# A two-layer decoder on eight cores: order of work at the end of the gathered attention and at the opening of the experts' half

## What was changed

Seven moves of instructions. In the attention: the first-half projections of tiles 0 to 2 (chunk 0) leave their place ahead of the last values; tile 0's goes behind the last values, tile 1's behind the last turn of the sums, tile 2's behind the turn of the attended rows, and tile 3's directly ahead of its second half. VectorE makes low parts 0 to 2 after key tiles 0 to 2 of the last group, and 3 and 4 ahead of the last division, which leaves one behind it. In the experts' opening: ScalarE writes the high part first, then plain, then square; the low part waits for the plain form; both low parts of VectorE come ahead of the gate; TensorE projects expert 0 of unit 0 ahead of the first logits and expert 1 ahead of the second logits, and the order of the banks follows.

```diff
@@ VectorE, the attention's loop over groups g and key tiles t
                         rest(pieces)
-                weights_low(range(3))
+                        if g == NG - 1 and t < 3:
+                            weights_low(range(t, t + 1))
+                weights_low(range(3, 5))
                 divide(b, NG - 1)
-                weights_low(range(3, len(w_pieces)))
+                weights_low(range(5, len(w_pieces)))
@@ TensorE, the same loop
-                            if n == 2 and t == 3 and g == NG - 1:
-                                for i in range(NT - 1):
-                                    project_attended(b, i, (0,))
                             next(pieces, None)
                         rest(pieces)
                 add_values(b, NG - 1, NT - 1)
+                project_attended(b, 0, (0,))
                 turn_back(NG - 1)
@@ TensorE, start
                 if b is not None:
-                    project_attended(b, NT - 1, (0,))
+                    project_attended(b, 1, (0,))
                     read(b, ("outs", NG - 1))
                     rest(turn(b, "aT", attended, range(1, DC)))
+                    project_attended(b, 2, (0,))
                     for i in range(NT):
-                        project_attended(b, i, (1,))
+                        project_attended(b, i, range(DC) if i == NT - 1 else (1,))
@@ experts_half: the plan of the banks
         fill("nT", 0, 0)
         fill("nT", 0, 1)
+        plan_qkv(0, range(1))
         fill("logit", 0, 0)
-        plan_qkv(0, range(1))
+        plan_qkv(0, range(1, 2))
         fill("logit", 0, 1)
-        plan_qkv(0, range(1, E_))
+        plan_qkv(0, range(2, E_))
@@ ScalarE, the three forms
-                    for what, dst, func, ready in (("plain", ft[u], ACT.Identity, plain_ready[u]),
-                                                   ("square", sq[u], ACT.Square, sq_ready[u]),
-                                                   ("high", nT[u][0], ACT.Identity, None)):
+                    for dst, func, done in ((nT[u][0], ACT.Identity, None), (ft[u], ACT.Identity, plain_ready[u].sem),
+                                            (sq[u], ACT.Square, f.read)):
@@ VectorE, low_part
-                    f = plan[("nT", k, u)]
-                    dve.wait_ge(f.read, f.at(p))
+                    dve.wait_ge(plain_ready[u].sem, plain_ready[u].at(p, k + 1))
@@ VectorE, the opening
                 low_part(0, 0)
+                low_part(0, 1)
                 gather(0, 0)
                 dve.wait_ge(consts, CONSTS)
                 rest(gating(0, 0))
-                low_part(0, 1)
                 gather(0, 1)
                 project(0, range(2))
@@ TensorE, logits: the square's wait
-                    pe.wait_ge(sq_ready[u].sem, sq_ready[u].at(p, k + 1))
+                    read(("nT", k, u))
@@ TensorE, the opening
                 turn(0, 0)
                 turn(0, 1)
+                pe.wait_ge(nT_ready[0].sem, nT_ready[0].at(p, 1))
+                project(0, range(1))
                 pe.wait_ge(consts, 2)
                 logits(0, 0)
-                pe.wait_ge(nT_ready[0].sem, nT_ready[0].at(p, 1))
-                project(0, range(1))
+                project(0, range(1, 2))
                 logits(0, 1)
-                project(0, range(1, E_))
+                project(0, range(2, E_))
```

More of the change, by code:

```diff
@@ L1322, in experts_half @@
         plain_ready = signals("plain_ready", 2)
-        sq_ready = signals("sq_ready", 2)
         nT_ready = signals("nT_low_ready", 2)
@@ L1420, in normed @@
                 def normed(k, u):
-                    for what, dst, func, ready in (("plain", ft[u], ACT.Identity, plain_ready[u]),
-                                                   ("square", sq[u], ACT.Square, sq_ready[u]),
-                                                   ("high", nT[u][0], ACT.Identity, None)):
-                        f = plan[("nT", k, u)]
-                        if what == "plain":
-                            act.wait_ge(f.full, f.at(p))
+                    f = plan[("nT", k, u)]
+                    act.wait_ge(f.full, f.at(p))
+                    for dst, func, done in ((nT[u][0], ACT.Identity, None), (ft[u], ACT.Identity, plain_ready[u].sem),
+                                            (sq[u], ACT.Square, f.read)):
                         for c in range(DC):
@@ L1431, in normed @@
                                                  bias=ln_b[k][:, c:c + 1])
[L1432 to L1435, removed]
+                        if done is not None:
+                            ins.then_inc(done, 1)
                 def gate(k, u):
```

## The computation

```
# layer 0, gathered cross attention: 64 given context tokens for each query, 16 heads of 16
scores = einsum('bqhd,bqkhd->bqkh', q, k) * SCALE
attn   = softmax(scores, axis=2)
out    = einsum('bqkh,bqkhd->bqhd', attn, v).reshape(b, nq, d) @ W_out.T
x      = layernorm(x + out)
# layer 0, attention with gated experts (8 of them, model width 256, head width 128)
n1 = layernorm(x) * ln1_w + ln1_b
rw = gating(n1, smha_sim, smha_gates)        # softmax over the experts that pass, normalised n1 @ sim
q, k, v = sum over e of rw[e] * (n1 @ proj[e])
```

## The kernel as it stood

| what | value |
|---|---|
| median of 3 runs | 406.39 us |
| the profiled execution's own time | 407.7 us |
| its span on the slowest core (core 7) | 405.9 us |
| spans of the 8 cores | 392.3 to 405.9 us |
| TensorE busy | 325.5 us (80%) |
| VectorE busy | 293.1 us (72%) |
| ScalarE busy | 144.2 us (36%) |
| GpSimd busy | 68.8 us (17%) |

### One profiled run, no edit

The page is one execution under the profiler, slowest core; times in us unless marked ns, Lnnn a source line. Parts: engine busy times, 40 slices in busy tenths (PEclk is TensorE's granted clock), DMA queues, the critical chain, the costliest instruction groups (busy, mean ns, idle before and its releaser), DMA issues. The chain is left out here.

```text
span 405.9 us, 4837 instructions; the slowest of 8 cores (392.3 to 405.9 us)
## 1 busy us (share of the span) xinstructions
PE 325.5 (80%) x1540; PEld 223.6 (55%) x1540; DVE 293.1 (72%) x883; ACT 144.2 (36%) x290; POOL 68.8 (17%) x86
## 2 busy tenths in 40 slices
PE   0487797899999889839999999598986869588813
PEld 0246485343333333329999756598985658355602
DVE  1599645799998956784686588759889687683562
ACT  0302252044535665104224222366453222554200
POOL 7212300000000000030265401134000001420020
PEclk9869565555555755775799999899998596955756
DMA  7707487000403000005045101640000000000000
GB/s 118 219 2 109 48 113 148 0 2 0 107 0 105 2 2 0 0 14 195 0 111 156 46 2 29 165 140 2 0 2 0 2 0 0 0 2 0 1 0 26
DMA packets 24913, 18.98 MB, mean 47 GB/s; under 512 B 6616, under 2 KB 22552, under 8 KB 24888
## 3 DMA queue, kind: packets, MB, share of 16 engines
q1 hardware_dynamic: 23336, 18.25, 19.4%
q10 hardware_dynamic: 1552, 0.42, 0.8%
HBM read 15.13 MB, written 0.26 MB: 38 GB/s over the span
## 5 line engine op out<-in xcount | busy, mean ns | idle before, releaser
L858 DVE SCALAR_TENSOR_TENSOR probs<-e,cntT 128x512 f32<-128x512 f32 x64 | 42.4, 682 | 8.0 <-ACT e L638 8.0
L833 DVE CUSTOM_DVE_ANT_0 bank<-bank,mask 128x512 f32<-128x512 f32 x64 | 43.4, 697 | 3.3 <-PE bank L1076 3.3
L638 ACT ACTIVATE e<-bank 128x512 f32<-128x512 f32 x64 | 34.2, 596 | 25.2 <-PE bank L1089 23.6
L1076 PE MATMUL bank<-k_stack,q_stack 48*128 48x512 f32 x64 | 40.7, 716 | 2.2 <-DVE mx L833 2.2
L1089 PE MATMUL bank<-q_stack,k_stack 50*128 50x512 f32 x64 | 37.8, 684 | 2.3 <-ACT e L638 2.2
L1089 PEld LDWEIGHTS bank<-q_stack,k_stack 50*128 50x128 f32 x64 | 16.9, 293 | 31.0 <-issue 19.9
L1100 PE MATMUL bank<-probs,v 128*32 128x512 f32 x128 | 29.4, 1011 | 0.7 <-DVE probs L858 0.7
L1076 PEld LDWEIGHTS bank<-k_stack,q_stack 48*128 48x128 f32 x64 | 17.9, 301 | 16.8 <-DVE mx L833 12.0
L1845 PE MATMUL bank<-e_w_high,wqkv_high 128*128 128x256 f32 x64 | 19.2, 300 | 9.2 <-DVE wqkv_low L1668 9.1
L511 POOL TENSOR_TENSOR rstd<-ve,neg_half 128x4 f32<-128x4 f32 x2 | 2.1, 1054 | 132.8 <-DVE ve L704 132.8
L1845 PE MATMUL bank<-wqkv_high,e_nT_high 128*128 128x384 f32 x64 | 23.8, 372 | 0.0
(11 more groups left out here) (372 smaller groups left out, 776.0 us busy)
## 6 DMA issues: line engine op xcount, KB each, us to landing
room<-in_L_ffn_w_dram SPq DMA_DIRECT2D x8, 512.0 KB, 3.7
q_stack<-wqkv_high SPq DMA_DIRECT2D x12, 128.0 KB, 5.5
k_stack<-wqkv_high SPq DMA_DIRECT2D x8, 128.0 KB, 5.7
room<-in_L_ffn_k_proj_dram SPq DMA_DIRECT2D x2, 512.0 KB, 4.9
m_fw_raw<-in_L_ffn_o_proj_dram SPq DMA_DIRECT2D x1, 1024.0 KB, 5.3
m_fw_raw<-in_L_attn_w2T_dram SPq DMA_DIRECT2D x1, 1024.0 KB
ft<-in_xT_dram SPq DMA_DIRECT2D x1, 512.0 KB, 8.7
x<-in_x_dram SPq DMA_DIRECT2D x1, 512.0 KB, 12.7
```

The lines of the kernel that those rows point to most:

```text
L638: act.activation(e[:, k % AHEAD, :], f.ap[:, :], ACT.Exp).then_inc(f.read, 1)
L833: dve.tensor_tensor_reduce(f.ap[:, :], f.ap[:, :], mask[:, i, :], 1.0, TINY, ALU.add, ALU.max, mx[:, i, hd:hd + 1]).then_inc(f.read, 1)
L858: dve.scalar_tensor_tensor(out=probs[:, k % (2 * HG), :], in0=e[:, k % AHEAD, :], scalar=1.0, in1=cntT[:, t, :], op0=ALU.min, op1=ALU.mult ...
L1076: pe.matmul(f.ap[:, :], stack["q"][g][0:3 * HD, hd % HG, i * P:(i + 1) * P], stack["k"][g][0:3 * HD, hd % HG, :], start=True, stop=True).t ...
```

## Expected

The prediction took a chain through both engines to bound the attention's end, and TensorE to bound the experts' opening. Its terms, -3.2 + 1.5 = -1.7 us, gave 404.7 us, range 402.0 to 407.6.

## Timing with the edit

New time over old: 1.016, so slower.

| what | before | after |
|---|---|---|
| median time | 405.58 us (4 runs, 404.66 to 406.84) | 414.05 us (4 runs, 409.52 to 414.36) |
| the profiled execution's span, slowest core | 405.9 us | 412.2 us |
| spans of its 8 cores | 392.3 to 405.9 us | 391.7 to 412.2 us |
| TensorE busy, slowest core | 325.5 us | 326.8 us |
| VectorE busy, slowest core | 293.1 us | 295.4 us |

The ratio is 1.016, with a 95% interval of 1.0109 to 1.0211: slower, where 404.7 us was forecast. TensorE's busy time grew by only 1.3 us and hides the loss: on the slowest core it fell by 3.5 us ahead of the experts' opening and grew by 4.3 us behind it, up to the last gelu, with the same instructions.

What follows compares the result with a forecast made beforehand.

Steps and rivals of the forecast that it cites:

- the attention's end: Last values to residual: values start up to 2.9 us sooner, fewer low parts give about 1 us; together 3.2 us gained.
- the feared half-clock case: Attention's end: TensorE stays at half clock there, so the gain is about 2.3 us, or 1.5 in the slower case.
- The opening's schedule: Experts' opening: projections begin near 184.5 us instead of 186.4, with 3.4 us of logits behind them instead of in the gap.
- the banks nearly sufficient: Experts' opening: the gate's result comes later, but the banks just about cover it; no time was added.
- the stage's loss: Experts' opening: bound by TensorE, the stage ends 184.5 + 3.4 - 186.35, about 1.5 us later.
- a gap at its head: Experts' opening: the clock rises inside this stage, and a gap at its start may put the rise off; no size given.
- The slower side that the forecast named: Attention's end at half clock gains only 1.5 us, opening without a free bank loses 3.5: 408.4 us; slower by over 0.5%: 0.14.

## Afterwards

### Why the forecast of 404.7 us was wrong

The main cause of the slower time is that the experts' half runs more of its matmuls at half clock, in two places: between the opening (the first turn of the experts' block) and the rise of the clock to full, 23.0 us instead of 17.9 on the slowest core, and in the feed-forward stage, 10.2 us instead of 3.4. On that core the span grew by 6.3 us: the opening came 2.0 us sooner (3.3 us gained at the attention's end, and 1.3 lost ahead of it, where the cores of the kernel before differ by 7.7 us among themselves), the stage of the projections behind it took 3.0 us more, the feed-forward stage 3.9 more, and the rest 1.4 more. With only the attention's part of the change the kernel took 402.54 us (ratio 0.985, 0.9774 to 0.9926); with only the experts' part it took 414.24 us (1.0169, 1.0111 to 1.0228); with both, 414.05 us.

**The attention's end was read rightly.** The forecast took 3.2 us off between the last values and the opening, since six projection matmuls (2.93 us) no longer held up the values and two low parts left the path. It measured 3.28 us on the slowest core, and 2.8 on average over the eight. The clock had risen to full on every core 9.8 us or more ahead of the opening, so the feared half-clock case did not come.

**The opening's schedule was read rightly, its clock was not.** The forecast had the first projection near 3.8 us behind the opening (it was 3.8), the logits as work that no longer fills the wait, and the banks nearly sufficient: the changed kernel shows one wait for a bank of about 1 us on two cores of eight, the two whose clock rose first. From that it put the stage's loss at 1.5 us. It saw that the rise of the clock lies in this stage and that a gap at its head might put it off, but priced this at nothing. That is the term that failed. On the slowest core the stage took 3.0 us more: 1.5 us of it is more idle time of TensorE, 1.90 instead of 0.35 us at the head, as the forecast had it, and the other 1.5 us is the same work at half clock for longer. The stage from the opening to the last projection grew from 43.8 to 47.9 us (by core) to 44.6 to 51.1 us. Where full clock came 7 to 9 us behind the opening it took 45 us, at 16 us 48, at 23 us 51; before, 10 us had given 44, and 18 us 48. Each microsecond that the rise is late costs 0.4 to 0.5 us: TensorE has little idle time in the stage, and 7.6 us more of half clock cost the kernel before 3.8 us.

Two things put the rise off, and they show best between cores with an equal lead, that is, whose clock had fallen to half equally long ahead of the opening. One is the new order of the forms, which opens a gap at the head: with the old order on TensorE, and only the high part first, the gap was 1.26 us instead of 0.35, and on the seven cores with a lead of 1.4 to 1.5 us the rise came 19.0 us behind the opening, against 8.7 to 9.1 on six cores with a lead of 1.2 to 1.6 us and everything in the opening as before. The gap and the projections' later start (6.6 us behind the opening instead of 5.7) were not told apart. The other is logits between the projections. In the changed kernel the rise came in the first run of projections or about 1 us behind it (7.2 and 8.8 us), about 1 us behind the second (15.9 and 16.1), or 5 us into the last (23.0 to 23.4). With both runs of logits moved behind two experts' projections it came within 9.8 us on all cores; four of them had a lead of 0.5 to 1.0 us, with which the changed kernel's cores took 16 to 23.4 us. The new order is not later at every lead, though: in the run with only the experts' part changed, two cores with a lead of 2.5 us rose at 7.7 and 7.8 us, where the kernel before took 18.

The kernel with the logits bunched was hardly faster (0.9977 against 1.0014, overlapping intervals). On four cores the clock fell once more under the bunched logits, on two it fell later, behind a wait for a bank, and on seven the gate came too late for the banks. What the clock does for the first stretch was confirmed; that this arrangement is cheaper was not.

The Trainium skill, "TensorE: Matmul & The Clock Gate", section "What's actually happening", puts it so: "the default state is throttled, and activity releases the throttle." The traces agree as far as they go: the changed kernel's slowest core came out of 5.25 us of idle time at a granted clock of 0.50 and reached 1.00 with TensorE at work. But the busy share alone did not say when: TensorE was busy 4.00 of every 4.00 us from 184 to 200 us, at a granted clock of 0.50.

**A second use of the changed function was not seen.** On the slowest core this is the larger term that the forecast lacks: 3.9 us in the feed-forward stage. The three forms are written by one function for both gates. The forecast weighed only the first. In the feed-forward gate the new order makes the squares the last form, and TensorE's logits there wait for it in the middle of a stage that ran at full clock but for one spell. Alone on top of the attention's change this cost the whole gain of that change: 406.21 us against 402.54 us (ratios 0.999 and 0.985), with three half-clock spells instead of one on five cores. With the old order of the forms put back there, and the rest of the change kept, the kernel took 408.32 us (1.0014), and every core had one spell. Over all traces, each of the 32 cores with the old order in that gate had one spell, whenever the stage began, and 27 of the 32 with the new order had two or three, the other 5 one.

**Why the attention's gain does not show in the total.** The time is that of the slowest core. The mean of the eight cores' spans nearly adds up (medians over the runs compared): before 400.2 us, attention alone 396.2 (-4.0), experts' part alone 407.8 (+7.6; in its profiled execution four cores had a granted clock of 0.81 for part of the time, which may be in this), both 404.3 (+4.1). The slowest core, though, lay 5.4 us above that mean before, 4.8 with the experts' part alone and 7.6 with both; that the uneven rise, core by core, widens the distance is likely but not shown, as it is uneven with the experts' part alone too. By the same means the opening of the attention experts costs +4.1 us (400.3 with only the feed-forward gate's order taken back, less 396.2) and the order of the forms in the feed-forward gate +4.6 (400.8, with it alone beside the attention's part, less 396.2). Both are rough: in the profiled executions 1.6 and 1.3 us of them lie ahead of the opening, where no edit sets the kernels apart, and the last kernel ran on another chip.

**The slower side that the forecast named**, 408.4 us, had the attention's end at half clock and the projections without a bank. Neither came, and its time was still too low.

Left open: which property of the waits and the logits brings the extra spells in the feed-forward stage, and why the rest of the kernel behind the last gelu, which no edit touches, took 93.4 us on seven cores of the run that kept TensorE's old order in the opening and 97.6 to 98.5 before. The clock was at half for 44.1 us of it there, and for 53.7 to 61.1 before; what set that is not known. Without these 4 to 5 us that run would have been slower than the kernel before (an estimate). Filling the gap at the head with other matmuls was not tried.

### What to carry to other kernels

Where a stage is bound by TensorE and opens at half clock, look up when the granted clock rises in it, on every core, and price a new gap or a move of small matmuls by what it does to that moment, at up to half a microsecond for each one that the rise is late (0.4 to 0.5 here). Before changing a helper, list all its uses and read the trace at each. Where the time is that of the slowest of several cores, compare the mean over the cores too: it shows gains that the slowest core hides.

### What the runs showed of the hardware

- TensorE can be busy without a break and stay at half clock: 16 us in the changed kernel (184 to 200 us, 0.50).
- The clock can fall while TensorE is fully busy: with two runs of logits (outputs of 8 and of 1 column) in a row it went from 1.00 to 0.51 in the stretch from 189 to 196 us, with 7.00 us of 7.00 busy.
- The same program gives different moments of the rise on different cores of one run: 7.2, 8.8, 15.9, 16.1 and four times 23.0 to 23.4 us behind the opening. They go with the time between the fall to half clock and the opening: 3.0, 1.5, 1.0 to 1.2 and 0.5 to 0.9 us.
- A third granted clock, 0.81, stood from about 260 us on, between the half-clock spells, on four cores of the run with only the experts' part changed and on two of the run with the old forms put back in the feed-forward gate; with three spells, the first to the last gelu took 56.4 to 57.1 us there and 53.6 to 53.7 at 1.00.
